# Dividing the attention probabilities by their sum on GpSimd before the value product, and forming that product with features on partitions, in a four-layer attention stack

## The chip, the cores and the metric

The kernel runs on all 8 cores of one Trainium2 chip. Each core works on its own 16 of 128 sequences and exchanges nothing with the others. The metric is device time in microseconds of the slowest core, median of several executions.

## The reference

The input is x, 128 sequences x 64 tokens x 128 features, and a context of the same shape. Four layers follow, each with a self attention and a cross attention (eight attention "sites", 0 to 7), 16 heads everywhere:

```python
scores = q @ k.T * dk ** -0.5          # masked in layers 0 and 1, causal in the self attentions of layers 0 to 2
attn = softmax(scores)                 # layer 1 (wide): rows with no valid key give 0
out = attn @ v                         # dk = 8, in layer 1 dk = 64
x = x + (out @ wo + bo)                # layer 0 has no wo
```

Layer norms stand around each site (after the addition in layers 0 and 1, before the projections in layers 2 and 3). Layers 0 to 2 end in a two-matrix feed-forward net (widths 128, 512, 512) and layer 3 in a mixture of 8 experts of width 512, each token taking the best two. All is float32. Sites 0 and 1 have no output projection; the six sites 2 to 7 have one. Sites 2 and 3 are the wide ones (16 heads x 64 features).

## The kernel before

**Tiling.** A core holds 1,024 tokens as 8 units (u) of 128 tokens, two sequences of 64 each; two units make a stream (s, 4 in all). Every site works through 8 units. Within a unit the scores are 128 tokens x 16 heads x 64 keys, so 128x1024 values.

**Order.** There is one list of steps, ORDER, written out by hand or by a planner ahead of time: tokens such as `scores:4.2` (site 4, stream 2) or `turn:4.5` (site 4, unit 5). Each engine walks the same list, executes its own share of every step and waits at semaphores where a step needs another engine. So each engine's queue is in order and fixed. `warm:n` makes TensorE do n matmuls of 128x256 bf16 whose output nobody reads; it keeps the engine busy at a place where it would wait.

**One unit of one site, by steps.** `scores`: TensorE fills PSUM `sc` (L732 wide, L760 narrow). `shift`: VectorE takes the largest score of each head (L1226) and subtracts it (L1230) into `probs`, a double buffer by u % 2; the subtraction waits for `turn` of unit u-2. `exp`: ScalarE, in place (L995). `turn`: TensorE transposes `probs` in 8 blocks of 128x128 (L782), so that keys are on partitions, and ScalarE copies them to `pT` (L1004). `pv`: product with the values. In narrow sites (L813) a 64-column slice of `pT` is the stationary operand and `v8`, two heads of 8 features and a column of ones each (18 columns), is the moving one; the result has tokens on partitions, and its ninth columns hold the sums. In wide sites (L799) both operands are 64x64, and the sums come from `sums` on VectorE (L1235). `scale`: VectorE takes the reciprocal (L1258, or L1242 and L1243) and multiplies the product, out of PSUM, into `att` (L1263 narrow, L1250 wide). `out_turn`: TensorE transposes `att` back so that features are on partitions (8 transposes L829 wide, one L834 narrow), and ScalarE copies it to `attT` (L1020). `residual`: TensorE multiplies by wo (L843, 8 chunks accumulated when wide, one when narrow), and `add` on VectorE adds it to the stream and takes statistics (L1275, L1093, L1094). GpSimd then does `rstd`, `norm` and `res` (L1394, L1395, L1418, L1438 to L1441) and half of the key masking of narrow sites (`k`, L1467). `norm_turn` transposes the normed tokens for the next projections. In sites 0 and 1 `scale` writes `scaled`, and no `out_turn` and no `residual` follow.

**Matmuls in the trace.** A float32 matmul of the program shows as two instructions in the trace, a transpose as one. So the 16 matmuls of a narrow `pv` are 32 rows of L813.

**PSUM ring.** All outputs but the scores go through four banks of `work`, taken in the order of the list.

**Weights.** All but half of the experts' weights fit at once; the experts' go over layer 1's place after its net is done. Site 4 reuses the buffer of the wide keys, so its keys wait until all scores of site 3 are done.

## Time and profile before

| | us |
|---|---|
| median of 3 executions | 617.0 |
| lowest and highest | 616.88, 695.52 |
| profiled execution, device time | 617.55 |
| its span on the slowest core (first to last instruction) | 615.8 |
| spans of the 8 cores | 610.9 to 615.8 |
| TensorE busy | 578.8 (94%) |
| VectorE busy | 440.6 (72%) |
| ScalarE busy | 335.9 (55%) |
| GpSimd busy | 216.3 (35%) |

The rows quoted further down name engines as PE (TensorE matmul), PEld (its weight load, which overlaps PE), DVE (VectorE), ACT (ScalarE), POOL (GpSimd). A time is in microseconds unless it says ns. A group's busy time counts overlapping instructions once, its mean is of one instruction from start to end, so a pipelined matmul's mean is longer than its share of the busy time. PEclk 1.00 is the full granted clock.

### The profile page before, as it was taken

How to read it: one execution, taken by the hardware profiler on the slowest of the kernel's cores; microseconds unless marked ns; L12 is line 12 of the kernel's file. 1: busy time of each engine (PE TensorE's matmuls, PEld its weight loads, DVE VectorE, ACT ScalarE, POOL GpSimd, SP SyncE). 2: the span in 40 equal slices, each digit the busy share in tenths (PEclk: the TensorE clock that was granted, in tenths of full speed). 3: DMA queues.
4: the chain of work that ended last, by engine and by line, in shares of the span. 5: the costliest groups of instructions: out<-in, count | busy, mean ns of one | idle time of the engine just before them, and what ended most of it. 6: DMA issues, size and time to landing. Idle time of an engine off the chain costs nothing.

```text
span 615.8 us, 18686 instructions; the slowest of 8 cores (610.9 to 615.8 us)
## 1 busy us (share of the span) xinstructions
PE 578.8 (94%) x7666; PEld 470.1 (76%) x7666; DVE 440.6 (72%) x999; ACT 335.9 (55%) x660; POOL 216.3 (35%) x323
## 2 busy tenths in 40 slices
PE   6869989999999999989999999999999899999998
PEld 3647667786977877867987668777777789899897
DVE  5968988988887797857768999968899843322122
ACT  2626675454434444425345545778888866544542
POOL 0234564551013200421689666647455211000000
PEclk9989999999999999999999999999999999999999
DMA  7960000000000000000004200000000000000001
GB/s 206 314 188 3 3 2 2 2 3 2 3 2 2 2 2 2 3 2 2 2 2 161 115 2 4 2 2 2 3 4 1 3 2 1 1 2 1 1 2 34
DMA packets 6259, 16.75 MB, mean 27 GB/s; under 512 B 1560, under 2 KB 4896, under 8 KB 5536
## 3 DMA queue, kind: packets, MB, share of 16 engines
q1 hardware_dynamic: 6176, 15.57, 8.0%
q8 instruction: 62, 1.02, 0.7%
q14 instruction: 21, 0.17, 0.1%
HBM read 15.04 MB, written 0.52 MB: 25 GB/s over the span
## 4 chain that ended last, share of the span: by engine, by line
PE 64%; DVE 18%; issue 8%; ACT 5%; POOL 4%; DMA 1%; SPq 0%; DVEq 0%; ACTq 0%; POOLq 0%
PE work L900 9%; PE work L675 9%; PE work L889 8%; PE work L843 6%; PE work L782 5%; DVE top L1226 5%; PE work L697 4%; PE work L799 3%; PE work L813 2%; PE sc L732 2%; PE work L829 2%; DVE probs L1230 2%; PE work L684 2%; DVE stat L1093 2%; PE sc L760 2%
## 5 line engine op out<-in xcount | busy, mean ns | idle before, releaser
L1004 ACT ACTIVATE pT<-work 128x512 f32<-128x512 f32 x128 | 69.3, 597 | 48.8 <-PE work L782 48.5
L1394 POOL TENSOR_SCALAR rstd<-stat 128x2 f32<-128x2 f32 x52 | 11.8, 228 | 225.8 <-DVE stat L1094 225.2
L1230 DVE TENSOR_TENSOR probs<-sc,top 128x1024 f32<-128x1024 f32 x64 | 78.4, 1224 | 7.0 <-PE work L782 4.9
L1047 ACT ACTIVATE hid_late<-work,col 128x256 f32<-128x256 f32 x144 | 60.4, 475 | 40.0 <-PE work L889 39.6
L1226 DVE TENSOR_REDUCE top<-sc 128x16 f32<-128x1024 f32 x64 | 77.8, 1216 | 4.6 <-PE sc L760 2.3
L782 PE MATMUL work<-const,probs 128*128 128x128 f32 x512 | 68.8, 278 | 8.5 <-issue 4.6
L995 ACT ACTIVATE probs<-probs 128x1024 f32<-128x1024 f32 x64 | 67.2, 1055 | 15.5 <-DVE probs L1230 15.2
L1418 POOL TENSOR_SCALAR normed<-raw,stat,rstd 128x128 f32<-128x128 f32 x88 | 70.0, 804 | 3.0
L782 PEld LDWEIGHTS work<-const,probs 128*128 128x128 f32 x512 | 56.8, 142 | 17.1 <-issue 13.2
L1377 DVE SCALAR_TENSOR_TENSOR raw<-work,gates,raw 128x128 f32<-128x128 f32 x64 | 22.4, 351 | 60.4 <-PE work L900 59.5
L900 PE MATMUL work<-w_sb,hid_late 128*128 128x128 f32 x512 | 60.9, 276 | 0.6 <-DVE raw L1377 0.6
L900 PEld LDWEIGHTS work<-w_sb,hid_late 128*128 128x128 f32 x512 | 59.4, 192 | 1.5 <-DVE raw L1377 0.8
L889 PE MATMUL work<-hT,w_sb 128*128 128x256 f32 x256 | 59.9, 382 | 0.7 <-ACT hid_late L1047 0.7
L813 PEld LDWEIGHTS work<-v,pT 128*64 128x64 f32 x1536 | 48.5, 138 | 8.7 <-issue 7.4
L813 PE MATMUL work<-v,pT 128*64 128x18 f32 x1536 | 52.0, 211 | 1.0 <-issue 0.6
L889 PEld LDWEIGHTS work<-hT,w_sb 128*128 128x128 f32 x256 | 46.5, 190 | 7.3 <-issue 1.1
L1020 ACT ACTIVATE attT<-work 128x512 f32<-128x512 f32 (+1 forms) x64 | 26.3, 438 | 45.5 <-PE work L829 33.8
L675 PE MATMUL work<-hT,w_sb 128*128 128x256 f32 x192 | 47.9, 381 | 0.2 <-DVE keys L1142 0.2
L843 PE MATMUL work<-w_sb,attT 128*128 128x128 f32 x320 | 46.3, 283 | 0.9 <-DVE raw L1275 0.5
L950 ACT ACTIVATE keys<-work,col 128x256 f32<-128x256 f32 x64 | 30.4, 475 | 28.5 <-PE work L675 28.3
L1142 DVE TENSOR_SCALAR keys<-work,col 128x256 f32<-128x256 f32 x64 | 30.6, 483 | 19.9 <-PE work L675 19.9
L843 PEld LDWEIGHTS work<-w_sb,attT 128*128 128x128 f32 x320 | 39.8, 191 | 6.2 <-issue 1.7
(141 smaller groups left out, 1015.0 us busy)
## 6 DMA issues: line engine op xcount, KB each, us to landing
w_sb<-weights SPq DMA_DIRECT2D x1, 4608.0 KB, 20.0
w_sb<-weights SPq DMA_DIRECT2D x2, 2048.0 KB, 12.9
row<-rows SPq DMA_DIRECT2D x1, 1344.0 KB, 9.7
w_sb<-weights SPq DMA_DIRECT2D x1, 1280.0 KB, 24.2
w_sb<-weights SPq DMA_DIRECT2D x1, 516.0 KB, 24.9
res<-x SPq DMA_DIRECT2D x4, 128.0 KB, 5.6
c_tok<-ctx SPq DMA_DIRECT2D x1, 512.0 KB, 12.2
bv_wide<-wide_bias SPq DMA_DIRECT2D x2, 256.0 KB, 20.7
```

Of the source, the lines that this page charges most:

```text
L675: nc.tensor.matmul(bank[:, 0:SW], W(f"w{name}{a}", c * P, P), src[:, cols], start=True, stop=True).then_inc(ring.filled(job), 1)
L782: i = nc.tensor.transpose(bank[:, c * P:(c + 1) * P], probs[:, u % 2, hp * P:(hp + 1) * P], ident)
L813: i = nc.tensor.matmul(bank[b * T:(b + 1) * T, hp * w:(hp + 1) * w], pT[:, u % 2, hp, b * T:(b + 1) * T], v8[:, (2 * (u % 4) + b) * HP + h ...
L843: i = nc.tensor.matmul(bank[:, 0:D], attT[:, c, :], W(f"wo{a}", c * D, D), start=c == 0, stop=c == chunks - 1)
L889: nc.tensor.matmul(bank[:, 0:SW], W(f"up_e{e}", f * P, P), hT[:, s * SW:(s + 1) * SW], start=True, stop=True).then_inc(ring.filled(job), 1)
L900: i = nc.tensor.matmul(bank[:, 0:D], hid(3, s)[:, f, j * P:(j + 1) * P], W(f"down_e{e}", f * D, D), start=f == 0, stop=f == FF // P - 1)
L995: nc.scalar.activation(probs[:, u % 2, :], probs[:, u % 2, :], ACT.Exp, scale=float(dk) ** -0.5).then_inc(exp_done, 1)
L1004: nc.scalar.activation(pT[:, u % 2, 4 * half:4 * half + 4, :], bank, ACT.Copy)\
L1047: nc.scalar.activation(hid(n if kind == "ffn_up" else 3, s)[:, f, :], bank[:, 0:SW], fn, bias=COL(bias, f)).then_inc(ring.read(job), 1)
L1226: link(nc.vector.tensor_reduce(top[:, u % 2, :].rearrange("p (g j) -> p g j", g=RG), S4, X_AXIS, ALU.max))
L1230: nc.vector.tensor_tensor(probs4, S4, top4, ALU.subtract).then_inc(scores_read, 1)
L1418: i = nc.gpsimd.tensor_scalar(normed[:, u, :], src[:, u, :], stat[:, u, 0:1], rstd[:, u:u + 1], ALU.subtract, ALU.mult)
```

## The change

For the six sites with a projection (2 to 7) the division moves ahead of the value product:

- `sums` now runs for all six sites on VectorE: the reduction over `probs`, the reciprocal, and in wide sites the factor for rows without a key.
- A new step `weigh` on GpSimd multiplies `probs` in place (128x1024 f32) by the reciprocals, broadcast over the keys. `turn` waits for it instead of for `exp`.
- `pv` has values stationary and `pT` moving, so features come out on partitions. Wide: `vW` 64x64 stationary, with the two sequences of a unit on crossed halves of the partitions. Narrow: `v32`, a new padded buffer (32 columns per pair of heads, zeros around), 32 columns stationary and 64 moving, four column groups, even and odd pairs accumulated.
- `scale` and `out_turn` are gone for these sites. A new step `att` on ScalarE copies the product from PSUM to the operand of `residual`.
- Wide `residual` takes 64 tokens at a time, the second sequence with a copy of wo whose halves are exchanged (`wx`, 2 x 1,024 more columns of weights). Narrow `residual` is as before, with `attT` double buffered.
- GpSimd clears `v32` once, at the start.
- ORDER is new as a whole. In it `warm` adds up to 302 matmuls where it was 122: 104 (before 89) ahead of `ffn_up:1.0`, of them 16 after the first `qk` (before none), and 198 (before 33) from `ffn_up:1.0` on, where sites 4 to 7 lie. Six `expert_up` and four `expert_down` steps (before five and four) stand ahead of `residual:7.7`, and three expert steps (before one) ahead of `shift:7.7`.

```diff
+                put(f"wx{a}", w)
...
+        v32 = sb("v32", [P, 16 + 2 * SB * HP * 32])
-        att = sb("att", [P, 2, H * DKB])
+        attW = attT[:].rearrange("p c t -> p (c t)").rearrange("p (b c t) -> p b c t", b=2, t=T)
...
                     elif kind == "turn":
-                        pe.wait_ge(exp_done, NU * a + u + 1)
+                        if SITES[a]["out"]:
+                            pe.wait_ge(weighed, WEIGH_N[(a, u)])
+                        else:
+                            pe.wait_ge(exp_done, NU * a + u + 1)
...
-                                for j in range(2):
-                                    keys = slice(j * T, (j + 1) * T)
-                                    for b in range(2):
-                                        i = nc.tensor.matmul(banks[j][b * T:(b + 1) * T, hp * DKB:(hp + 1) * DKB],
+                                for b in range(2):
+                                    for j in range(2):
+                                        keys, to = slice(j * T, (j + 1) * T), (j + b) % 2 * T
+                                        i = nc.tensor.matmul(banks[b][to:to + T, hp * T:(hp + 1) * T],
+                                                             vW[keys, 2 * (u % 2) + b, hp, :],
                                                              pT[keys, u % 2, hp, b * T:(b + 1) * T],
-                                                             vW[keys, 2 * (u % 2) + b, hp, :],
...
+                        elif SITES[a]["out"]:
+                            bank = ring.take(pe, step)
...
+                            for b in range(2):
+                                for odd in range(2):
+                                    for c in range(4):
+                                        hp = 2 * c + odd
+                                        lo = 16 + 32 * ((2 * (u % 4) + b) * HP + hp) - 16 * odd
+                                        i = nc.tensor.matmul(bank[32 * c:32 * c + 32, b * T:(b + 1) * T],
+                                                             v32[:, lo:lo + 32], pT[:, u % 2, hp, b * T:(b + 1) * T],
+                                                             start=odd == 0, stop=odd == 1, skip_group_check=True)
...
-                    elif kind == "out_turn":
...
-                                    i = nc.tensor.transpose(bank[:, c * P:(c + 1) * P],
-                                                            att[:, u % 2, hp * P:(hp + 1) * P], ident)
...
                     elif kind == "residual":
...
-                            i = nc.tensor.matmul(bank[:, 0:D], attT[:, c, :],
-                                                 W(f"wo{a}", c * D, D), start=c == 0, stop=c == chunks - 1)
+                            for c in range(HP):
+                                for b, w in enumerate(("wo", "wx")):
+                                    i = nc.tensor.matmul(bank[b * T:(b + 1) * T, 0:D], attW[:, b, c, :],
+                                                         W(f"{w}{a}", c * D, D), start=c == 0, stop=c == HP - 1,
+                                                         skip_group_check=True)
...
-                    elif kind == "out_turn":
+                    elif kind == "att":
...
+                                nc.scalar.activation(attW[:, b, :, :], bank, ACT.Copy).then_inc(ring.read(job), 1)
...
                     elif kind == "sums":
-                        link(nc.vector.tensor_reduce(den[:, u % 2, :], heads(probs[:, u % 2, :]), X_AXIS, ALU.add))
+                        link(nc.vector.tensor_reduce(den_u, heads(probs[:, u % 2, :]), X_AXIS, ALU.add))
+                        i = nc.vector.reciprocal(den_u, den_u)
+                        if SITES[a]["wide"]:
...
+                            i = nc.vector.tensor_scalar(den_u, den_u, some_key, None, ALU.mult)
+                        i.then_inc(den_done, 1)
                     elif kind == "scale":
-                        if SITES[a]["wide"]:
...
-                            for half in range(2):
...
-                                nc.vector.tensor_tensor(
-                                    att[:, u % 2, 512 * half:512 * half + 512].rearrange("p (h d) -> p h d", d=DKB),
...
+                nc.gpsimd.memset(v32[:], 0.0).then_inc(v32_zeroed, 1)
...
+                    elif kind == "weigh":
+                        a, u = step[1:]
...
+                        pool.wait_ge(den_done, WEIGH_N[(a, u)])
+                        P4 = probs[:, u % 2, :].rearrange("p (h k) -> p h k", k=T)
+                        r4 = den[:, u % 2, :].rearrange("p (h o) -> p h o", o=1).to_broadcast([P, H, T])
+                        nc.gpsimd.tensor_tensor(P4, P4, r4, ALU.mult).then_inc(weighed, 1)
```

## Rows read from the trace of the kernel before

**Rows 1.** The page's head: span and cores.

```profile
span 615.8 us, 18686 instructions; the slowest of 8 cores (610.9 to 615.8 us)
```

**Rows 2.** Busy time of each engine by stretch (us from the start).

```profile
core 5: us, PE busy (x) PEld busy (x) DVE busy (x) ACT busy (x) POOL busy (x), PEclk, DMA share, GB/s
0.00:136.00 136.00, 118.72 (x1737) 86.70 (x1741) 109.28 (x245) 73.56 (x143) 60.39 (x91) 0.99 0.27 82
136.00:288.00 152.00, 148.19 (x2370) 118.83 (x2360) 119.22 (x218) 65.99 (x121) 27.12 (x42) 1.00 0.01 2
288.00:321.00 33.00, 32.41 (x374) 26.48 (x372) 23.58 (x64) 13.87 (x29) 22.14 (x34) 1.00 0.01 2
321.00:360.00 39.00, 35.83 (x475) 27.89 (x461) 34.88 (x75) 18.95 (x35) 29.42 (x44) 1.00 0.30 109
360.00:405.00 45.00, 42.66 (x668) 33.65 (x668) 42.23 (x89) 31.71 (x60) 27.07 (x41) 1.00 0.01 2
405.00:420.00 15.00, 14.24 (x163) 12.55 (x162) 8.23 (x32) 10.44 (x22) 11.03 (x18) 1.00 0.00 1
420.00:486.00 66.00, 62.29 (x1001) 49.99 (x987) 60.30 (x113) 55.13 (x106) 34.12 (x49) 1.00 0.01 2
486.00:616.00 130.00, 124.43 (x936) 114.00 (x931) 42.81 (x168) 66.25 (x149) 5.03 (x8) 1.00 0.02 5
```

**Rows 3.** The chain that ended last, by line, from 136 to 288 us.

```profile
by line: PE work L675 27.5%; PE work L843 16.3%; PE work L697 14.2%; PE work L799 10.1%; PE work L829 8.3%; PE sc L732 8.2%; PE work L782 7.2%; PE sc L721 3.5%; issue 2.5%; PE work L613 1.3%; PE work L860 0.4%; PE work L852 0.4%
```

**Rows 4.** The same view from 420 to 486 us (the answer cuts the line).

```profile
by line: DVE top L1226 24.1%; issue 19.1%; DVE probs L1230 10.1%; PE work L782 8.6%; PE sc L760 5.9%; DVE v L1218 4.9%; DVE stat L1093 3.2%; DVE att L1263 3.2%; PE work L813 3.2%; DVE den L1258 2.8%; DVE raw L1275 2.7%; PE work L843 2.0%; A
```

**Rows 5.** Instruction groups on TensorE, shapes apart: busy us, mean ns of one.

```profile
L843 PE MATMUL work<-w_sb,attT 128*128 128x128 f32 x320 | 46.3, 283 | 0.9 <-DVE raw L1275 0.5 <-ACT attT L1020 0.4
L829 PE MATMUL work<-const,att 128*128 128x128 f32 x128 | 16.8, 274 | 0.0
L697 PE MATMUL work<-w_sb,hT 128*64 128x512 f32 x64 | 14.7, 600 | 0.0
L770 PE MATMUL work<-kT,first_q 128*32 128x64 f32 x64 | 2.7, 240 | 2.1 <-issue 2.1
```

**Rows 6.** L829 alone, from 136 to 288 us: PE busy, PEld busy.

```profile
136.00:288.00 152.00, 14.60 (x112) 12.58 (x112) 1.00 0.01 2
```

**Rows 7.** TensorE in order of time: start us, us, line, count.

```profile
19.81 1.47 PE L640 MATMUL work<-quad_rows 128*128 128x256 bf16 x12
...
370.30 1.11 PE L813 MATMUL work<-v,pT 128*64 128x18 f32 x32 [0.24 <-issue]
...
378.85 0.27 PE L834 MATMUL work<-const,att 128*128 128x128 f32 x1
```

**Rows 8.** Instruction groups on VectorE that the change touches.

```profile
L1250 DVE TENSOR_TENSOR att<-work,den 128x512 f32<-128x512 f32 x32 | 20.6, 687 | 9.6 <-PE work L799 9.4
L1235 DVE TENSOR_REDUCE den<-probs 128x16 f32<-128x1024 f32 x16 | 19.4, 1211 | 0.3
L1258 DVE RECIPROCAL den<-work 128x16 f32<-128x16 f32 x48 | 12.1, 252 | 1.9 <-PE work L813 1.2
L1263 DVE TENSOR_TENSOR att<-work,den 128x128 f32<-128x128 f32 x32 | 9.3, 291 | 1.1
L1242 DVE RECIPROCAL den<-den 128x16 f32<-128x16 f32 x16 | 3.8, 239 | 0.2
```

**Rows 9.** GpSimd's two-input operations of three sizes.

```profile
L1467 POOL TENSOR_TENSOR keys<-kT,const 128x512 f32<-128x512 f32 x24 | 25.4, 1057 | 41.1 <-ACT kT L960 29.0 <-ACT kT L958 11.5
L1438 POOL TENSOR_TENSOR res<-normed,row 128x256 f32<-128x256 f32 x24 | 17.5, 731 | 0.7
...
L1434 POOL TENSOR_TENSOR row<-row 128x128 f32<-128x128 f32 x3 | 1.4, 451 | 0.2
```

**Rows 10.** The in-place exponential on ScalarE, whole run.

```profile
L995 ACT ACTIVATE probs<-probs 128x1024 f32<-128x1024 f32 x64 | 67.2, 1055 | 15.5 <-DVE probs L1230 15.2
```

**Rows 11.** L1230 from 180 to 240 us.

```profile
L1230 DVE TENSOR_TENSOR probs<-sc,top 128x1024 f32<-128x1024 f32 x6 | 7.3, 1224 | 0.2
```

**Rows 12.** L1230 from 300 to 360 us.

```profile
L1230 DVE TENSOR_TENSOR probs<-sc,top 128x1024 f32<-128x1024 f32 x7 | 8.6, 1225 | 0.2
```

More of the change, by code:

```diff
@@ new lines @@
+ctx_norm:0 norm:3.0 pv:2.3 att:2.3 sums:2.5 turn:2.4 add:2.2 shift:2.6 v:2.2 residual:2.3 exp:2.6 add:2.3
+pv:2.4 sums:2.6 weigh:2.4 weigh:2.5 att:2.4 qk:3.0 res:2.3 turn:2.5 residual:2.4 exp:2.7 shift:2.7 weigh:2.6
+add:2.4 norm_turn:3.1 turn:2.6 att:2.5 rstd:3.1 sums:2.7 norm:3.1 weigh:2.7 exp:3.0 att:2.6 scores:3.0
+rstd:3.2 res:3.0 shift:3.0 weights:3 pv:2.5 v:2.3 sums:3.0 add:2.5 residual:2.5 ctx_stats:2 norm:3.2 res:3.1
+pv:2.6 qk:3.1 shift:3.1 turn:2.7 residual:2.6 res:3.2 exp:3.1 weigh:3.0 norm_turn:3.2 weigh:3.1 add:2.6
@@ new lines @@
+att:3.4 scores:3.3 shift:3.6 pv:3.4 shift:3.7 add:3.4 sums:3.6 weigh:3.6 turn:3.5 ctx_rstd:2 norm_turn:4.0
+residual:3.4 pv:3.5 v:3.3 weigh:3.7 residual:3.5 weights:2 rstd:4.2 exp:3.6 sums:3.7 res:4.1 att:3.5 exp:3.7
+ffn_up:1.0 turn:3.6 add:3.5 ffn_down:1.0 turn:3.7 norm:4.2 pv:3.6 res:4.2 rstd:5.0 pv:3.7 norm:5.0
+ffn_down:1.1 residual:3.6 res:5.0 rstd:4.3 ctx_stats:3 rstd:6.0 add:3.6 add:3.7 att:3.6 stats:6.0 norm:6.0
+att:3.7 norm_turn:4.1 rstd:5.1 residual:3.7 stats:6.1 norm:4.3 norm:5.1 ffn_up:1.1 ffn_down:1.2 ffn_down:1.3
@@ new lines @@
+exp:4.3 norm:5.3 q:4.2 att:4.1 sums:4.2 sums:4.3 res:5.3 residual:4.0 stats:6.6 stats:6.7 weigh:4.2 add:4.0
+rstd:6.3 weigh:4.3 v:4.2 pv:4.1 scores:4.2 shift:4.4 warm:8 turn:4.2 att:4.2 residual:4.1 warm:4 pv:4.2
+add:4.1 norm:6.3 res:6.1 rstd:7.0 norm:7.0 turn:4.3 warm:3 norm_turn:6.3 exp:4.4 att:4.3 shift:4.5 exp:4.5
+warm:5 k:4.3 sums:4.4 pv:4.3 q:4.3 v:4.3 norm_turn:7.0 residual:4.2 sums:4.5 weigh:4.4 k:5.0 scores:4.3
+res:7.0 add:4.2 turn:4.4 weigh:4.5 ctx_rstd:3 residual:4.3 shift:4.6 add:4.3 q:5.0 exp:4.6 pv:4.4 sums:4.6
@@ new lines @@
+att:4.4 warm:7 turn:4.5 residual:4.4 rstd:7.1 shift:4.7 res:6.2 att:4.5 add:4.4 norm:7.1 weigh:4.6 v:5.0
+res:6.3 pv:4.5 warm:2 residual:4.5 scores:5.0 exp:4.7 warm:13 turn:4.6 norm_turn:7.1 att:4.6 exp:5.0 sums:4.7
+warm:4 pv:4.6 turn:4.7 weigh:4.7 add:4.5 shift:5.0 shift:5.1 rstd:7.2 norm:7.2 exp:5.1 k:5.1 att:4.7 q:5.1
+sums:5.0 weigh:5.0 k:5.2 pv:4.7 weigh:5.1 v:5.1 residual:4.6 add:4.6 scores:5.1 residual:4.7 turn:5.0
+ctx_turn:7.1 sums:5.1 add:4.7 rstd:7.3 att:5.0 shift:5.2 warm:8 pv:5.0 norm:7.3 norm_turn:7.2 shift:5.3
@@ new lines @@
+add:5.0 ctx_turn:7.0 exp:5.2 residual:5.0 turn:5.1 q:5.2 sums:5.2 exp:5.3 pv:5.1 weigh:5.2 sums:5.3
+norm_turn:7.3 att:5.1 k:5.3 weigh:5.3 rstd:8.0 residual:5.1 norm:8.0 add:5.1 scores:5.2 exp:5.4 v:5.2
+shift:5.4 q:5.3 turn:5.2 res:7.1 res:8.0 turn:5.3 weigh:5.4 shift:5.5 att:5.2 sums:5.4 sums:5.5 weigh:5.5
+exp:5.5 warm:1 pv:5.2 warm:2 pv:5.3 rstd:8.1 add:5.2 norm:8.1 norm_turn:8.0 residual:5.2 add:5.3 scores:5.3
+residual:5.3 att:5.3 ffn_up:2.0 turn:5.4 shift:5.6 res:8.1 res:7.2 weigh:5.6 shift:5.7 turn:5.5 pv:5.4
@@ new lines @@
+sums:5.6 rstd:8.2 att:5.4 pv:5.5 res:7.3 add:5.4 add:5.5 exp:5.6 norm_turn:8.1 att:5.5 sums:5.7 residual:5.4
+exp:5.7 warm:14 residual:5.5 ffn_up:2.1 ffn_down:2.0 ffn_down:2.1 ffn_down:2.2 turn:5.6 v:5.3 weigh:5.7
+rstd:9.0 ffn_down:2.3 turn:5.7 pv:5.6 norm:9.0 add:5.6 att:5.6 norm_turn:9.0 rstd:9.1 norm:9.1 pv:5.7 att:5.7
+residual:5.6 k:6.0 v:6.0 norm_turn:9.1 weights:4 norm:8.2 rstd:8.3 residual:5.7 q:6.0 norm:8.3 k:6.1 add:5.7
+scores:6.0 norm_turn:8.2 q:6.1 ffn_up:2.2 norm_turn:8.3 ctx_norm:2 ctx_norm:3 shift:6.0 exp:6.0 shift:6.1
@@ new lines @@
+shift:6.5 turn:6.3 rstd:10.1 q:6.3 sums:6.4 pv:6.3 att:6.2 scores:6.3 sums:6.5 residual:6.2 residual:6.3
+exp:6.5 add:6.2 add:6.3 shift:6.6 res:9.3 shift:6.7 res:9.2 att:6.3 norm_turn:10.0 k:7.1 turn:6.4 warm:5
+turn:6.5 v:6.3 exp:6.6 pv:6.4 q:7.0 sums:6.6 pv:6.5 norm:10.1 att:6.4 add:6.4 residual:6.4 exp:6.7 res:10.0
+att:6.5 scores:7.0 sums:6.7 res:10.1 weigh:6.6 norm_turn:10.1 shift:7.0 weigh:6.7 warm:5 q:7.1 k:7.2 turn:6.6
+exp:7.0 warm:8 turn:6.7 pv:6.6 shift:7.1 add:6.5 k:7.3 sums:7.0 residual:6.5 att:6.6 pv:6.7 add:6.6
```

262 lines of the change are left out of this document (108 added, 154 removed).

## The prediction

> **What bounds the kernel now.** I read four views. First the page's head: the slowest core's span is 615.8 us and the other cores lie within 5 us of it, so one core stands for all [rows 1]. The profiled execution took 617.55 us, the median of the runs is 617.0, so changes worked out in the span can be added to 617.0.
>
> Second, busy time by stretch [rows 2]. I cut the span where a new kind of work begins: sites 0 and 1 and the first net (to 136 us), the wide sites 2 and 3 (to 288), the net of width 512 (to 321), site 4 (to 360), site 5 (to 405), the third net (to 420), sites 6 and 7 (to 486), experts (to the end). The reader should compare two columns. In the wide sites TensorE is busy 148.2 of 152 us and VectorE only 119.2. In sites 4 to 7 both are nearly full: VectorE 34.9 of 39, 42.2 of 45 and 60.3 of 66 us, TensorE 35.8, 42.7 and 62.3. In the experts TensorE is busy 124.4 of 130 us and VectorE a third of that.
>
> Third, the chain that ended last, in the two kinds of stretch. From 136 to 288 us it is TensorE alone, one line after the other, with the transposes L829 at 8.3% [rows 3]. From 420 to 486 us the largest shares are VectorE's: L1226 and L1230 make 34%, and L1218, L1093, L1263, L1258, L1275 another 17% [rows 4]. So a microsecond of TensorE is worth a microsecond in sites 2 and 3, and a microsecond of VectorE is worth one in sites 4 to 7. Fourth, the instruction groups give the prices.
>
> **TensorE in the wide sites: a gain.** `out_turn` goes away: 128 transposes in 16.8 us, 1.05 us a unit, 112 of them inside the TensorE-bound stretch with 14.6 us [rows 5, 6]. Wide `pv` keeps its count and its 64x64 shapes, so I price it at nothing. Wide `residual` turns 16 instructions of 128x128 into 32 of 128x64 with 128 columns moving. The nearest row is L697, also 128x64: 64 instructions of 512 columns in 14.7 us, 0.230 us apiece with a mean of 0.600 from start to end, so two run side by side [rows 5]. A quarter of the columns gives 0.057 us, 32 make 1.8 us. Before, 16 at 46.3/320 = 0.145 us make 2.3 us, a mean that also holds the lone pairs of narrow sites. Bounds are -0.5 us a unit (by these two) and +2.3 (if nothing overlaps). I take 0, since L697 overlaps. VectorE loses 20.6 us of L1250 there, which only adds slack; the reciprocals just move into `sums` [rows 8]. The stretch gains 14 us, with 0.6 us given back for the longer way through GpSimd, which the queued projections L675 and L697 cover [rows 3].
>
> **VectorE in sites 4 to 7: a loss.** Before, the sums of narrow sites came free, as a ninth column of the product. Now each of 32 units needs the reduction over 128x1024 (1.211 us, L1235) and a reciprocal (0.239, L1242). Gone are L1258 (0.252) and L1263 (0.291) [rows 8]. Net +0.91 us a unit, 29 us over the 32, in the stretches where VectorE is the fullest engine but one.
>
> **GpSimd: `weigh`.** Its 128x1024 multiply has no row. Two-input operations took 451 ns on 128 columns, 731 on 256 and 1057 on 512 [rows 9]. The first two give 2.2 ns a column, hence 2.4 us. L1467, which like `weigh` has one operand constant along the inner axis, gives (1057-170)/512 = 1.7 ns with 170 ns of fixed cost, hence 1.9 us. Bounds 1.9 and 2.4; I take 2.1. The Trainium skill, "GPSIMD Engine Reference", section 3.1 (Elementwise), states 4497 ns for 2048 columns against 2293 on VectorE and calls VectorE the rule for such work; my estimate from that page is 2.25 us for 1024, which would put the sum below about 1 us higher. In the wide sites this hides: POOL is busy 27 of 152 us [rows 2], and 14 x 2.1 = 29 more fit. In site 4 it does not: 29.4 + 8 x 2.1 = 46 us against a stretch of 39 and against VectorE's 34.9 + 7.3 = 42. `rstd`, `norm`, `res`, the key masks and `weigh` stand in one in-order queue there, so a late `weigh` also holds the next stream's norm. In site 5 GpSimd gets 27.1 + 16.8 = 44 us, in sites 6 and 7 34.1 + 33.6 = 68, both below VectorE. The buffer loop (subtract 1.22, exp 1.06, sum and reciprocal 1.45, `weigh` 2.1, turn about 1.1, together 7 us for two alternating buffers [rows 8, 10, 11]) is 3.5 us a unit, below VectorE's 60.3/16 + 0.9 = 4.7.
>
> **TensorE in sites 4 to 7: hidden.** Narrow `pv` was 32 instructions in 1.11 us [rows 7]. The nearest for the new shape is L770, 32 columns stationary, 64 moving: 64 in 2.7 us, 0.042 apiece with the tails of its eight small groups in it [rows 5]. So 32 cost at most 1.35 us and, at the pitch of a longer run, perhaps 0.6. The transpose L834 took 0.27 us [rows 7]. 165 more `warm` matmuls at 1.47/12 = 0.12 us [rows 7] are 20 us. That leaves TensorE fuller by at most 20 us and, with 0.4 + 0.15 us a unit saved, by 3; VectorE's and GpSimd's waits hide either. If this cover fails, the warm-ups cost at most those 20 us. `att` on ScalarE replaces L1020 with the same shapes: nothing. Clearing `v32` on GpSimd and the 1 MB of extra weights come in the first microseconds, long before use: nothing.
>
> **The sum.**
> - To 136 us: 15 more warm-ups, +2.
> - Wide sites: -14.
> - Net of width 512: two units of L829, four `weigh`s (22.1 + 8.4 = 31 us on GpSimd, in 33): -1.
> - Site 4, GpSimd 46 us plus 1 of waiting: 47 for 39, +8.
> - Site 5, VectorE 42.2 + 7.3 = 49.5, at 97% busy (it was 94%; TensorE no longer competes): 51 for 45, +6.
> - Third net: VectorE was idle for 6.8 of 15 us and takes in the sums of four late units of site 5: -4.
> - Sites 6 and 7: 60.3 + 14.6 = 75, at 97%: 77 for 66, +11.
> - Experts: one or two more steps, some 1.9 us each, lie under site 7: -3.
>
> Together +5: 617 + 5 = 622 us. I chose 97%, the largest free choice; before's 91 to 94% is in a rival.
>
> **The rivals.**
> *Slower: the two serial engines hold one another.* `sums` must wait for `exp`, `weigh` for `sums`, `turn` for `weigh`, and VectorE's next subtraction for `turn`, all in fixed queues. For it speaks that before, with an easier chain, VectorE reached 91% in sites 6 and 7 [rows 2]. With those shares and `weigh` at 2.4 us: site 4 (48.5/0.95) +12, site 5 +8, sites 6 and 7 (75/0.914) +16, wide only -12, rest +1: 617 + 25 = 642 us, from 629 up. It decides once the wait between `sums` and `turn` is over about 3 us a unit. Chance 0.24.
> *Faster: the gain stays and the sums fill gaps.* VectorE is idle for 29 of the 198 us from 288 to 486 [rows 2]. If the new order leaves it 4%, (169 + 29)/0.96 = 207, +9 for the four stretches. With all of L829 (-17) and 9 us of TensorE time freed in sites 6 and 7 filled with experts: 617 - 17 = 600 us, from 605 down. Against it: gaps in the nets are there because TensorE works for them. Chance 0.20.
> *The engines block each other's memory port.* If VectorE stood still during half of each of 32 `weigh`s, 32 x 1.05 = +34 us, 656. Against it: L1230 took 1224 ns where GpSimd was hardly busy and 1225 where it was three quarters busy [rows 11, 12]. The Trainium skill, "SBUF — State Buffer", section "SBUF: two separate sides", has the shared pair blocked only against VectorE operations with two SBUF inputs or in a two-port mode; these rows agree. Chance 0.03.
> *The half-width residual matmuls do not overlap.* 16 x 2.3 = +37 in the wide sites, 659 us. L697 speaks against. Chance 0.03.
>
> **How the numbers follow.** The forecast has 0.50. A measurement of this kernel tells about 2% from no change, 12.3 us, so the bounds are 604.7 and 629.3. Faster: 0.20. Slower: 0.24 + 0.03 + 0.03 = 0.30. Same: 0.50. The forecast's own range is 608 to 629 (wide gain 12 to 17, `weigh` 1.9 to 2.4, busy share 93 to 99%). For 8 in 10 I go into both neighbours: 602 to 640.
>
> **What the new profile would show.** L829, L834, L1250 and L1263 gone, L1235 48 times at 1.21 us. `weigh` 48 times at 1.9 to 2.4 us; over 2.6 the slow rival wins. The wide stretch, from the first L1226 of site 2 to the last of site 3, done in about 138 us where they took 152. In sites 4 to 7 VectorE over 95% busy and TensorE idle or in L640; if VectorE is under 92% busy there and waits for TensorE's L782, the slow rival holds. Sites 6 and 7 in some 77 us. L1230 still 1.22 us. I am wrong if the wide stretch doesn't shrink (then a price on TensorE, or the way over GpSimd, was missed), or if sites 4 to 7 grow by under 10 us (then VectorE was not their bound).

## The result, and the profile after

| | us | against the kernel before |
|---|---|---|
| before, median beside it | 616.9 | |
| changed, median | 636.0 (633.5 to 637.4) | 1.0306 [1.0264, 1.0349] |
| changed, profiled execution: span | 634.9 | +19.1 |

The changed kernel is 3.1% slower, about 19 us. The forecast was 622, within 602 to 640, in the case "within 2%". The time lies in the range but in another case. Some executions of every kernel here run several per cent longer, with one die at a lower clock; all ratios leave them out.

The page of the changed kernel, head and busy times, answers to [rows 1]:

```profile
span 634.9 us, 19157 instructions; the slowest of 8 cores (628.9 to 634.9 us)
## 1 busy us (share of the span) xinstructions
PE 577.4 (91%) x7942; PEld 455.2 (72%) x7942; DVE 450.5 (71%) x967; ACT 344.6 (54%) x664; POOL 308.5 (49%) x372
```

TensorE was busy as long as before (578.8), but 41.7 us of it is now in warm-ups (L641), where it was 18.1 (L640). VectorE has 10 us more, GpSimd 92 us more. To see where the 19 us came, both kernels have to be cut at the same events. My cuts of [rows 2] weren't such events: site 2 in truth begins at 113 us, not at 136. The next two fences are cut where each site's first maximum is taken on VectorE (L1226 before, L1238 after), and at the last maximum of site 7. Their rows are sites 2, 3 with the second net, 4, 5 with the third net, 6, 7, and the tail of experts.

Busy time by stretch, kernel before:

```profile
core 5: us, PE busy (x) PEld busy (x) DVE busy (x) ACT busy (x) POOL busy (x), PEclk, DMA share, GB/s
113.30:204.50 91.20, 89.66 (x1385) 69.55 (x1382) 75.57 (x142) 41.39 (x78) 27.59 (x42) 1.00 0.01 2
204.50:321.70 117.20, 113.75 (x1689) 92.66 (x1689) 87.48 (x182) 49.69 (x93) 39.44 (x61) 1.00 0.01 2
321.70:365.00 43.30, 40.03 (x537) 30.80 (x536) 38.92 (x82) 22.81 (x42) 33.53 (x50) 1.00 0.27 99
365.00:420.40 55.40, 52.34 (x752) 42.81 (x750) 46.10 (x111) 38.28 (x74) 33.77 (x51) 1.00 0.01 2
420.40:452.30 31.90, 30.43 (x474) 24.52 (x475) 28.94 (x53) 27.64 (x53) 17.82 (x26) 1.00 0.01 3
452.30:482.60 30.30, 29.15 (x495) 23.82 (x493) 28.65 (x59) 24.10 (x47) 13.72 (x21) 1.00 0.01 2
482.60:615.80 133.20, 126.79 (x950) 115.64 (x948) 45.25 (x170) 69.64 (x155) 7.21 (x11) 1.00 0.02 5
```

The same events in the changed kernel:

```profile
core 1: us, PE busy (x) PEld busy (x) DVE busy (x) ACT busy (x) POOL busy (x), PEclk, DMA share, GB/s
113.60:202.20 88.60, 82.00 (x1353) 63.24 (x1353) 69.52 (x133) 41.23 (x75) 39.03 (x46) 1.00 0.01 2
202.20:318.20 116.00, 108.97 (x1854) 84.91 (x1855) 76.03 (x157) 50.21 (x93) 56.65 (x72) 1.00 0.01 3
318.20:369.30 51.10, 46.81 (x615) 33.22 (x614) 48.41 (x92) 23.32 (x43) 48.58 (x60) 1.00 0.23 84
369.30:428.20 58.90, 50.28 (x731) 37.14 (x730) 49.22 (x99) 37.37 (x71) 46.42 (x54) 0.94 0.01 2
428.20:469.90 41.70, 35.70 (x538) 27.03 (x537) 38.86 (x65) 34.24 (x64) 35.65 (x39) 1.00 0.01 2
469.90:510.20 40.30, 36.35 (x594) 28.05 (x593) 37.86 (x78) 27.03 (x51) 25.98 (x26) 1.00 0.01 2
510.20:634.90 124.70, 118.53 (x868) 109.19 (x866) 41.69 (x145) 67.06 (x147) 9.54 (x11) 1.00 0.02 5
```

| stretch | before | after | difference | forecast |
|---|---|---|---|---|
| to the start of site 2 | 113.3 | 113.6 | +0.3 | +2 |
| sites 2 and 3, second net | 208.4 | 204.6 | -3.8 | -15 |
| site 4 | 43.3 | 51.1 | +7.8 | +8 |
| site 5, third net | 55.4 | 58.9 | +3.5 | +2 |
| sites 6 and 7 | 62.2 | 82.0 | +19.8 | +11 |
| tail of experts | 133.2 | 124.7 | -8.5 | -3 |
| sum | 615.8 | 634.9 | +19.1 | +5 |

The reader should see two things. In the wide sites TensorE's busy time fell by 12.4 us (203.4 to 191.0), yet the stretch fell by 3.8, for its idle time rose from 5.0 to 13.6. From site 4 to the last maximum of site 7 the time rose from 160.9 to 192.0 us and VectorE's busy time from 142.6 to 174.4: +31.1 beside +31.8. Part of this isn't lost: expert work was moved forward out of the tail, which gave 8.5 us back.

The wide stretch can be split at the last maximum of site 3. Up to there it went from 174.9 to 167.0 us (-7.9, with TensorE's work down by 15.6), and from there to site 4 from 33.5 to 37.6 (+4.1, with TensorE's work up by 3.2), as the new list puts more work behind that point. The prediction had 152 us for sites 2 and 3, since it began them at 136.

The other cores agree. Sites 4, 6 and 7 and the tail took the same on all eight within 0.2 us, before and after. The cores differ in when site 2 begins (108.6 to 115.0 us after, 110.2 to 113.5 before), by up to 3 us in the wide stretch, which by the medians of the eight cores fell by 2.6 us (207.3 to 204.7), and in site 5, where the clock differs (next section but one).

The instruction groups of the changed kernel, shapes apart, which answer to [rows 5, 8, 9, 10]:

```profile
L1429 POOL TENSOR_TENSOR probs<-probs,den 128x1024 f32<-128x1024 f32 x48 | 91.1, 1902 | 82.9 <-DVE den L1254 57.3 <-DVE den L1249 25.6
L1248 DVE TENSOR_REDUCE den<-probs 128x16 f32<-128x1024 f32 x48 | 57.8, 1205 | 7.2 <-ACT probs L999 6.7
L1249 DVE RECIPROCAL den<-den 128x16 f32<-128x16 f32 x48 | 12.1, 253 | 1.7
L1242 DVE TENSOR_TENSOR probs<-sc,top 128x1024 f32<-128x1024 f32 x64 | 78.4, 1225 | 5.4 <-PE work L786 3.4
L843 PE MATMUL work<-w_sb,attT 128*64 128x128 f32 x512 | 31.3, 275 | 0.4 <-ACT attT L1027 0.3
L803 PE MATMUL work<-pT,vW 64*64 64x64 f32 x1024 | 20.0, 221 | 8.6 <-issue 8.5
L818 PE MATMUL work<-pT,v 128*32 128x64 f32 x1024 | 21.8, 227 | 3.3 <-ACT attT L1031 1.6 <-ACT pT L1008 1.4
```

The prices are near the working: `weigh` 1.90 us (1.9 to 2.4 given), the sums 1.21, the wide residual 31.3 us for 16 units where a unit of 16 full-width matmuls took 2.0 (so zero, as taken), narrow `pv` 21.8/32 = 0.68 us a unit (0.6 to 1.35 given). What failed is what the time does with them.

The chain that ended last, by line, from 428.2 to 510.2 us (sites 6 and 7) answers to [rows 4] (the line is cut at its end):

```profile
by line: POOL probs L1429 11.5%; DVE probs L1242 10.2%; DVE top L1238 10.0%; DVE den L1248 9.9%; issue 8.4%; ACT L1057 4.7%; DVE v L1230 4.5%; POOL res L1450 3.4%; ACT hid_late L1057 3.3%; PE work L818 3.0%; PE work L786 2.7%; DVE stat L110
```

Before, VectorE's maximum and subtraction led it with 34%. Now `weigh` is the largest share and the sums stand beside the other two: the chain runs through both serial engines.

One entry has nothing to do with either. "ACT L1057" without a tile is ScalarE loading the table for the activation of the third net and the experts, 1.28 us each time; L926 loads the exponential's back. One of them:

```profile
498.67 1.28 ACT L1057 ACT_TABLE_LOAD   x1 [0.90 <-PE work L893]
```

In the stretch of sites 6 and 7 six such loads start, where two started before, because the new list puts a step of the third net between exponentials of site 6 and more expert steps between those of site 7. Four of the six lie in the chain; the three at L1057 are its 4.7%.

### The profile page after: what moved, and what is told of

Same layout as the page of the kernel before. It is cut to its first block, busy times and chain, and to the rows that moved or that the text cites. A ratio compares the mean times of both kernels' runs of the same rounds, so it can differ in the third digit from the quotient of the medians.

```text
span 634.9 us, 19157 instructions; the slowest of 8 cores (628.9 to 634.9 us)
## 1 busy us (share of the span) xinstructions
PE 577.4 (91%) x7942; PEld 455.2 (72%) x7942; DVE 450.5 (71%) x967; ACT 344.6 (54%) x664; POOL 308.5 (49%) x372
## 4 chain that ended last, share of the span: by engine, by line
PE 56%; DVE 21%; POOL 9%; issue 7%; ACT 6%; DMA 1%; SPq 0%; DVEq 0%; ACTq 0%; POOLq 0%
PE work L904 9%; PE work L676 9%; PE work L893 8%; PE work L843 4%; DVE top L1238 4%; PE work L698 4%; PE work L786 4%; DVE probs L1242 4%; DVE den L1248 3%; PE work L803 3%; POOL probs L1429 2%; POOL normed L1420 2%; PE work L685 2%; PE sc L733 2%; ACT L1057 2%
## 5 line engine op out<-in xcount | busy, mean ns | idle before, releaser
L1429 POOL TENSOR_TENSOR probs<-probs,den 128x1024 f32<-128x1024 f32 x48 | 91.1, 1902 | 82.9 <-DVE den L1254 57.3
L1238 DVE TENSOR_REDUCE top<-sc 128x16 f32<-128x1024 f32 x64 | 77.4, 1210 | 11.6 <-PE sc L733 6.1
L1242 DVE TENSOR_TENSOR probs<-sc,top 128x1024 f32<-128x1024 f32 x64 | 78.4, 1225 | 5.4 <-PE work L786 3.4
L1057 ACT ACTIVATE hid_late<-work,col 128x256 f32<-128x256 f32 x144 | 60.0, 477 | 37.8 <-PE work L893 36.8
L999 ACT ACTIVATE probs<-probs 128x1024 f32<-128x1024 f32 x64 | 67.5, 1058 | 16.8 <-DVE probs L1242 16.3
L786 PE MATMUL work<-const,probs 128*128 128x128 f32 x512 | 68.7, 278 | 6.8 <-POOL probs L1429 2.8
L786 PEld LDWEIGHTS work<-const,probs 128*128 128x128 f32 x512 | 57.0, 142 | 17.0 <-POOL probs L1429 9.8
L1248 DVE TENSOR_REDUCE den<-probs 128x16 f32<-128x1024 f32 x48 | 57.8, 1205 | 7.2 <-ACT probs L999 6.7
L893 PEld LDWEIGHTS work<-hT,w_sb 128*128 128x128 f32 x256 | 46.5, 190 | 9.1 <-issue 3.4
L676 PE MATMUL work<-hT,w_sb 128*128 128x256 f32 x192 | 48.4, 384 | 1.8 <-DVE keys L1152 1.8
L641 PE MATMUL work<-quad_rows 128*128 128x256 bf16 x302 | 41.7, 280 | 1.0 <-ACT kT L964 0.7
L676 PEld LDWEIGHTS work<-hT,w_sb 128*128 128x128 f32 x192 | 35.3, 190 | 8.6 <-DVE keys L1152 2.4
L1027 ACT ACTIVATE attT<-work 128x512 f32<-128x512 f32 x32 | 17.5, 596 | 43.5 <-PE work L803 34.1
```

Of the source, the lines that this page charges most:

```text
L676: nc.tensor.matmul(bank[:, 0:SW], W(f"w{name}{a}", c * P, P), src[:, cols], start=True, stop=True).then_inc(ring.filled(job), 1)
L786: i = nc.tensor.transpose(bank[:, c * P:(c + 1) * P], probs[:, u % 2, hp * P:(hp + 1) * P], ident)
L893: nc.tensor.matmul(bank[:, 0:SW], W(f"up_e{e}", f * P, P), hT[:, s * SW:(s + 1) * SW], start=True, stop=True).then_inc(ring.filled(job), 1)
L999: nc.scalar.activation(probs[:, u % 2, :], probs[:, u % 2, :], ACT.Exp, scale=float(dk) ** -0.5).then_inc(exp_done, 1)
L1057: nc.scalar.activation(hid(n if kind == "ffn_up" else 3, s)[:, f, :], bank[:, 0:SW], fn, bias=COL(bias, f)).then_inc(ring.read(job), 1)
L1238: link(nc.vector.tensor_reduce(top[:, u % 2, :].rearrange("p (g j) -> p g j", g=RG), S4, X_AXIS, ALU.max))
```

## The experiments

Time lost against before is given as (ratio - 1) x 617, so that the changed kernel stands at +18.9 us. The intervals are 1 to 3 us to either side, so most pairs of these kernels differ for certain only from 3 to 4 us on. Kernels whose stand-ins change the result are read for their time alone. The theories: **A**, VectorE's added sums set the time of sites 4 to 7; **B**, the chain through both serial engines sets it; **C**, the length of `weigh` costs the wide sites their gain; **D**, against it, TensorE's "issue" gaps and the new list do; **E**, TensorE's queue with its warm-ups sets sites 4 to 7; **F**, the fixed list holds the time whatever engine is relieved; **G**, VectorE's load is the cause and the fixed list hid its relief; **H**, something else in the new scheme is.

**1. Short sums in the narrow sites** (e1).

```diff
-                        link(nc.vector.tensor_reduce(den_u, heads(probs[:, u % 2, :]), X_AXIS, ALU.add))
+                        if SITES[a]["wide"]:
+                            link(nc.vector.tensor_reduce(den_u, heads(probs[:, u % 2, :]), X_AXIS, ALU.add))
+                        else:
+                            link(nc.vector.tensor_scalar(den_u, top[:, u % 2, :], 0.0, 64.0, ALU.mult, ALU.add))
```

> The changed kernel with one edit: in sites 4 to 7 the reduction of 128x1024 in `sums` (1.205 us) is replaced by an instruction on 128x16 that writes the constant 64 (its output is not the reference's); waits, `weigh` and the list stay. Theory A, VectorE's own added work sets sites 4 to 7 (93 to 95% busy there): 32 x about 1.0 us go, 605 us (600 to 612). Theory B, the longer chain of waits sums, weigh, turn sets them, VectorE's load doesn't: only the latency of 1 us in one of several overlapping units goes, 620 to 630 us.

Measured: 634.1 us, 1.0282 [1.0244, 1.0321], +17.4. Neither number came: the relief is 1.5 us, within the noise. Sites 4 to 7 took 187.0 us instead of 192.0. But the stand-in wasn't small always. VectorE and GpSimd in order of time in that kernel (start us, us):

```profile
442.76 0.25 DVE L1252 RECIPROCAL den<-den 128x16 f32<-128x16 f32 x1
444.02 1.70 DVE L1251 TENSOR_SCALAR den<-top 128x16 f32<-128x16 f32 x1 [1.02 <-ACT probs L999]
445.76 0.25 DVE L1252 RECIPROCAL den<-den 128x16 f32<-128x16 f32 x1
...
443.79 1.90 POOL L1432 TENSOR_TENSOR probs<-probs,den 128x1024 f32<-128x1024 f32 x1
446.09 1.90 POOL L1432 TENSOR_TENSOR probs<-probs,den 128x1024 f32<-128x1024 f32 x1 [0.40 <-DVE den L1252]
```

An operation on 16 columns, whose shortest took 0.11 us, took 1.70 and ended as the `weigh` beside it ended. So this stand-in brought a new effect with it (last section), and experiment 5 repeats it with another.

**2 and 3. `weigh` on 4 of 64 keys of each head,** in the narrow sites (e2), then in the wide ones (e3; the second has the condition without `not`):

```diff
-                        nc.gpsimd.tensor_tensor(P4, P4, r4, ALU.mult).then_inc(weighed, 1)
+                        n_ = 4 if not SITES[a]["wide"] else T
+                        nc.gpsimd.tensor_tensor(P4[:, :, 0:n_], P4[:, :, 0:n_], r4[:, :, 0:n_], ALU.mult).then_inc(weighed, 1)
```

> The changed kernel with one edit: in sites 4 to 7 `weigh` multiplies 4 of 64 keys per head (128x64) instead of all, so the other probabilities stay undivided (output not the reference's). 1.9 us of GpSimd becomes about 0.3. Theory A (VectorE's load): within 5 us of the changed kernel, 631 to 636 us. Theory B (the chain over GpSimd): 32 x up to 1.6 us, at least 15 us less, 605 to 621 us.

> The changed kernel with `weigh` reduced to 4 of 64 keys in sites 2 and 3 only (output not the reference's). TensorE idled 13.6 us between the first scores of site 2 and those of site 4, before 5.0. Theory C, this idle time is the wait for the way over GpSimd: 6 to 10 us less, 626 to 630 us. Rival D, it is the new list and TensorE's own issue gaps, and the 1.9 us are hidden: within 2 us, 634 to 638 us.

The narrow one has no ratio; its profiled execution took 634.8 us, in A's range, with a span of 633.0, and its sites 4 to 7 took 189.0, 3 us less for 47 us of GpSimd work taken out. Theory B in its simple form, that `weigh`'s length alone is what costs, falls. The wide one: 633.9 us, 1.0275 [1.0245, 1.0305], +17.0; the wide stretch took 202.5 us instead of 204.6. C falls too: the length of `weigh` explains at most 2 of the 11 us that the wide sites missed. That is about what D named (634 to 638); what the gaps are is in the next section.

**4. The change in the wide sites alone** (h1). Sites 4 to 7 have the old code and, from `norm_turn:4.1` on, the old list but for the steps that the new part had already taken. Two places of the edit:

```diff
-                        if SITES[a]["out"]:
+                        if SITES[a]["wide"]:
                             pe.wait_ge(weighed, WEIGH_N[(a, u)])
...
-                                dst = v32[ps, 16:].rearrange("p (x c) -> p x c", c=32)[:, records, half * DK:half * DK + DK]
+                                dst = v8[ps, records, half * (DK + 1):half * (DK + 1) + DK]
```

> The change made in the wide sites 2 and 3 alone: new list up to the first norm of site 4, from there the steps, the list and the code of the kernel before (`v8`, `scale`, one transpose per unit). Output is the reference's. If the two halves of the change add up as the traces show them: 617 minus about 4 us in the wide sites, 613 us (611 to 615). Rival: the wide half alone loses too, since its gain showed only because work was pushed into later stretches: 617 us or more.

Measured: 614.9 us, 0.9958 [0.9938, 0.9979], -2.6 us. As forecast (611 to 615), and 0.4% better than the kernel before. So the change splits: -2.6 us with the wide half, and by difference +21.5 for the narrow half with its list. Busy time by stretch, wide sites with the second net, then sites 4 to 7:

```profile
core 3: us, PE busy (x) PEld busy (x) DVE busy (x) ACT busy (x) POOL busy (x), PEclk, DMA share, GB/s
112.70:320.20 207.50, 194.09 (x3205) 150.55 (x3202) 145.95 (x291) 91.00 (x168) 95.67 (x117) 0.98 0.01 2
320.20:480.70 160.50, 152.05 (x2254) 122.20 (x2253) 142.49 (x304) 112.59 (x214) 98.93 (x146) 1.00 0.08 28
```

The idle time of TensorE in the wide stretch, 13.4 us, is here too, so it belongs to the wide half. The stretch is only 0.9 us shorter than before on this core, whose clock was 0.98 there.

**5. The late warm-ups removed** (e4), all 198 from `ffn_up:1.0` on; one line of the list:

```diff
-ffn_up:1.3 res:5.2 ffn_down:1.6 ffn_down:1.7 warm:4 norm_turn:6.1 exp:4.0 warm:5 k:4.1 q:4.1 v:4.1 exp:4.1
+ffn_up:1.3 res:5.2 ffn_down:1.6 ffn_down:1.7 norm_turn:6.1 exp:4.0 k:4.1 q:4.1 v:4.1 exp:4.1
```

> The changed kernel without the 198 `warm` matmuls from `ffn_up:1.0` on. Theory E, TensorE's own queue sets part of sites 4 to 7, with the warm-ups in it: up to 198 x 0.12 = 24 us less, 612 to 630 us, if the clock holds. Theory A or B (VectorE or GpSimd): the warm-ups lie in waits, 632 to 637 us. If the granted clock falls below 0.95 in sites 4 to 7, more than 637.

Measured: 639.9 us, 1.0345 [1.0295, 1.0394], +21.3: not faster, and 2.4 us slower is within the noise. E falls. Sites 4 and 5 in that kernel:

```profile
319.60:371.90 52.30, 38.58 (x525) 26.71 (x524) 48.47 (x91) 22.93 (x42) 48.57 (x60) 0.95 0.24 82
371.90:430.80 58.90, 48.64 (x708) 37.79 (x707) 49.27 (x100) 37.82 (x71) 46.52 (x54) 0.90 0.01 2
```

The granted clock is 0.95 and 0.90 where it was 1.00 and 0.94. The warm-ups are no cost in sum; whether they hide in waits or pay for themselves by the clock isn't separated.

**6. Short sums again, by a stand-in that isn't held** (e5): a reduction over 64 constant columns in place of 1,024.

```diff
-                        link(nc.vector.tensor_reduce(den_u, heads(probs[:, u % 2, :]), X_AXIS, ALU.add))
+                        if SITES[a]["wide"]:
+                            link(nc.vector.tensor_reduce(den_u, heads(probs[:, u % 2, :]), X_AXIS, ALU.add))
+                        else:
+                            link(nc.vector.tensor_reduce(den_u, K("iota").rearrange("p (h k) -> p h k", k=4), X_AXIS, ALU.add))
```

> As e1, but the stand-in for the reduction is itself a reduction, over 128x64 constants (about 0.22 us): e1's stand-in, a 128x16 operation from SBUF to SBUF, took up to 1.77 us while GpSimd ran `weigh`, so e1 did not relieve VectorE of all it was meant to. Output not the reference's. Theory A (VectorE's load): 32 x 1.0 us less, 602 to 612 us. Theory F, a list of steps that fixes the order so that no one engine's relief shows: within 6 us of the changed kernel, 630 to 637 us.

Measured: ratio 1.0243 [1.0198, 1.0289], +15.0. It cost 209 ns each. VectorE's busy time in sites 4 to 7 fell from 174.4 to 146.0 us, the stretch from 192.0 to 185.6. So 28 us of VectorE work gone bring 6 us there and 3.9 in all, just clear of the noise. A's range (602 to 612) is missed by 20 us, F's (630 to 637) came.

**7. Both stand-ins, 2 and 6, in one kernel** (e6).

```diff
+                            link(nc.vector.tensor_reduce(den_u, K("iota").rearrange("p (h k) -> p h k", k=4), X_AXIS, ALU.add))
...
+                        n_ = 4 if not SITES[a]["wide"] else T
```

> e5's stand-in for the sums and e2's short `weigh` together in sites 4 to 7: both of the change's additions there are nearly free (output not the reference's). If VectorE and GpSimd set these sites by turns: 617 us or less (the level before). Theory F (the list, with TensorE's queue): still over 624 us.

Measured: 628.1 us, 1.0169 [1.0133, 1.0205], +10.4, in F's range. Sites 4 to 7 of it:

```profile
core 4: us, PE busy (x) PEld busy (x) DVE busy (x) ACT busy (x) POOL busy (x), PEclk, DMA share, GB/s
318.50:501.20 182.70, 164.52 (x2472) 126.28 (x2470) 144.92 (x329) 121.12 (x226) 108.83 (x177) 0.98 0.07 25
```

VectorE has 144.9 us of work there (142.6 before), GpSimd 108.8 (98.9), and still the stretch takes 182.7 us where it took 160.9. Some 8.5 of these 21.8 us are the expert work moved forward, as in the changed kernel. What VectorE waits for in that stretch (us in total, times, longest):

```profile
DVE raw L1278 <- PE work L848: 7.5, 9, 2.0
DVE probs L1242 <- PE work L786: 4.9, 4, 2.9
DVE v L1230 <- PE work L706: 4.6, 6, 2.0
DVE den L1251 <- ACT probs L999: 4.2, 6, 1.1
DVE top L1238 <- PE sc L761: 2.8, 3, 1.7
DVE raw L1304 <- PE work L864: 2.7, 3, 2.2
```

VectorE stands idle for 37.8 us of this stretch, where it was 17.6 in the changed kernel and 18.3 before. The time that the sums left became waiting, for TensorE's residual, transposes and values and for the exponential, spread over many places.

**8. Both stand-ins without the late warm-ups** (e7). Edits 5 and 7 together:

```diff
-ffn_up:1.3 res:5.2 ffn_down:1.6 ffn_down:1.7 warm:4 norm_turn:6.1 exp:4.0 warm:5 k:4.1 q:4.1 v:4.1 exp:4.1
+ffn_up:1.3 res:5.2 ffn_down:1.6 ffn_down:1.7 norm_turn:6.1 exp:4.0 k:4.1 q:4.1 v:4.1 exp:4.1
```

> e6 and e4 together. Theory E: e6 minus up to 24 us, below 612 us. If warm-ups only fill waits: the same as e6 within 3 us, or more if the granted clock falls.

Measured: 631.3 us, 1.0239 [1.0191, 1.0287], +14.7. It is 4.3 us slower than experiment 7, so E falls again. Even with both serial engines relieved, the warm-ups aren't what fills the time; the clock of sites 4 to 7 fell from 0.98 to 0.95.

**9 to 11. The same stand-ins with the list rearranged** for their durations: 6 again (e8), 2 again (e9), 7 again (e10). The neighbourhood of `scores:6.1` in the last:

```diff
-scores:6.1 q:6.2 weigh:6.1 turn:6.0 k:6.2 shift:6.3 exp:6.2 att:6.0 warm:7 turn:6.1 rstd:9.3 norm:9.3 sums:6.2
+scores:6.1 ffn_down:2.6 sums:6.1 exp:6.1 ffn_down:2.7 norm_turn:9.2 shift:6.2 turn:6.0 shift:6.3 q:6.2 norm:9.3
```

> e5 (sums nearly free in sites 4 to 7) with its list of steps from `ffn_up:1.0` on rearranged to suit the shorter operation; the same steps and warm-ups. In the fixed list e5 was only some 4 us faster than the changed kernel. Theory G, VectorE's added load is the cause and the fixed list hid its relief: 6 us or more below e5, so under 626 us. Rival H, something else in the new scheme holds sites 4 to 7: within 3 us of e5.

> e2 (`weigh` nearly free in sites 4 to 7) with its list rearranged in the same way. Theory G: GpSimd's time is not what sets these sites, so within 4 us of e2, 630 to 635 us. If the way over GpSimd is the cause: under 626 us.

> e6 (both nearly free) with its list rearranged in the same way. Theory G: 615 to 622 us, near the level before, since with both additions free sites 4 to 7 have less work on every engine than before. Rival H: 625 us or more, as in the fixed list (628).

| list | sums short | `weigh` short | both short |
|---|---|---|---|
| as in the change | +15.0 | (no ratio) | +10.4 |
| rearranged | +10.9, 1.0177 [1.0146, 1.0209] | +23.6, 1.0383 [1.0353, 1.0412] | +7.5, 1.0121 [1.0092, 1.015] |

None of the three came as forecast. The short sums (e8, about 628) miss G (under 626) and stand at the edge of H (4.1 us below e5 by the ratios, where 3 were allowed); the short `weigh` (e9, 639.6) is slower than both of its ranges; both together (e10, about 624.5) miss G (615 to 622) and stand just under H (625 or more). With its list rearranged, taking the sums away brings 18.9 - 10.9 = 8.0 us instead of 3.9, both 11.4 instead of 8.5. A short `weigh` alone made it 4.7 us slower than the change itself, so a rearranged list isn't a better list as such.

**12. The wide-only kernel of experiment 4 with its list rearranged** (h2), no work changed:

```diff
-scores:6.1 exp:6.1 turn:6.0 shift:6.2 norm_turn:9.2 shift:6.3 norm:9.2 turn:6.1 q:6.2 exp:6.2 scale:6.0 rstd:9.3
+scores:6.1 norm_turn:9.2 scale:6.0 turn:6.0 res:9.0 turn:6.1 pv:6.0 rstd:9.3 exp:6.2 scale:6.1 q:6.2 k:6.2 norm:9.3
```

> h1 (the change in the wide sites alone, output the reference's) with its whole list rearranged. h1 freed TensorE of 12 us of work and gained 2 to 3; if the rest is lost to places where the list lets TensorE wait, 607 to 613 us. If it is lost to the operations' own latencies, 614 to 616 us.

Measured: 619.3 us, 1.0047 [1.0029, 1.0065], 5.5 us slower than experiment 4 with the same work, outside both ranges. So the order alone is worth 5 us in this kernel, and a difference of that size can't be put down to an engine.

The new narrow code under the old order of sites 4 to 7, and the old code under the new order, were not run. So the +21.5 of the narrow half holds its code and its order together.

## Why the prediction was right or wrong

**The sum of the prediction said +5, the kernel gave +19.** In the table above the forecast's largest miss is the wide sites (11 us), the second sites 6 and 7 with the tail (+8 given, +11.3 measured). The range held the time only because it reached into the slow rival; the likeliest case, within 2%, didn't come.

**Wide sites, -14 (-15 with the net): the failed step.** Its prices were right: the transposes are gone (16.8 us), the half-width residual cost nothing more. TensorE's busy time fell by 12.4: less 16.8 and 1.0 for the transposes and the residual, plus 1.6 for 13 more warm-ups, and the rest in small rises of other groups. What failed is the sentence that only 0.6 us is given back because TensorE's queued projections cover the longer way: 8.6 us of new idle time came in its place. What TensorE waited for in the wide sites and the net, before (us in total, times, longest):

```profile
PE work L799 <- issue: 3.7, 4, 1.7
PE sc L751 <- POOL keys L1467: 0.4, 1, 0.4
```

and after:

```profile
PE work L803 <- issue: 8.5, 7, 1.6
PE work L676 <- DVE keys L1152: 1.8, 1, 1.8
PE work L614 <- ACT attT L1027: 0.8, 1, 0.8
PE work L856 <- ACT attT L1027: 0.8, 1, 0.8
```

Over half of the new idle time (4.8 of 8.6 us) stands at the value product and is "issue": the trace shows nothing that the engine waits for. Such a gap lies within the 64 matmuls of one unit:

```profile
225.20 0.88 PE L803 MATMUL work<-pT,vW 64*64 64x64 f32 x43
227.43 0.57 PE L803 MATMUL work<-pT,vW 64*64 64x64 f32 x21 [1.35 <-issue]
```

They exist before the change (four, 3.7 us), they are seven after it, and a short `weigh` in the wide sites left nearly the whole time as it was (experiment 3).

Their places tell more. Number TensorE's rows of the trace by their start: matmuls, weight loads and its semaphore instructions together. On core 1 of the changed kernel the gaps over 0.9 us at L803 stand before rows 3516, 3771, 5820, 6587, 7355 and 8379. The distances are 255, 2049, 767, 768 and 1024, that is 1, 8, 3, 3 and 4 times 256, give or take one. The other cores have them at these same rows, all or all but the last, or at rows eight lower on the two cores whose traces have eight records fewer. The kernels of experiments 3, 4, 7, 11 and 12 have theirs at no other rows than these. Before the change they stand at 5052 and, on four cores, at 7868: eleven times 256 apart, and the first of them six times 256 behind 3516. So the gaps hang on the position in TensorE's own instruction stream and not on another engine, and they cost time where such a position falls among the small matmuls of a wide value product: at most twice before, six times after. That is an accident of the list, which a price per instruction doesn't see. What the chip does at these positions the traces don't show.

The rest is ordinary hand-offs, a late key or a late copy, which the stretch had hardly any of when TensorE was 98% busy. I had taken the busy time removed as time gained; only 3.8 of 12.4 us was.

**VectorE in sites 4 to 7: sized rightly, then misread.** The added work was right (29 us given, 31.8 measured, of which some 3.6 is work that the tail lost). The stretches grew by as much as VectorE's work. The 97% busy share that I chose for site 5 and for sites 6 and 7 didn't come: in sites 6 and 7 it is 93.6% (76.7/82.0), where it was 92.6% (57.6/62.2), and over sites 4 to 7 with the third net 90.8%, where it was 88.6%. The third net didn't take the sums in: VectorE's idle time in site 5 with that net was 9.3 us and is 9.7. Site 4's +8 was measured as +7.8, but the busy times there are 48.6 us for GpSimd and 48.4 for VectorE, for which I had 42. GpSimd wasn't alone the bound, and so the good number is partly luck.

**Site 5 and the clock, a term that the sum lacks.** Site 5 with the net was given +2 and measured +3.5. TensorE's granted clock in it was 1.00 before on seven cores (55.5 us) and 0.97 on one (56.8). In the changed kernel it is 0.97 on six cores (57.1 to 57.6 us) and 0.94 on two (58.3 and 59.0). On the slowest core, in steps of 7 us (columns as in the stretch views):

```profile
390.00:397.00 7.00, 4.41 (x68) 3.25 (x52) 6.82 (x14) 2.32 (x4) 6.50 (x7) 1.00 0.00 1
397.00:404.00 7.00, 6.79 (x108) 4.32 (x107) 5.17 (x9) 3.56 (x8) 6.94 (x7) 0.51 0.01 4
```

TensorE was busy for 4.4 of 7 us, and then worked at about half the full clock, the lower of its two levels. By those rows, 1.3 us for a fall of 0.03, an estimate is that some 2.6 of the slowest core's 3.5 us go with the clock and not with VectorE.

But the reason, "VectorE is the bound", isn't what the experiments showed. Taking its sums out brought 3.9 us, or 8.0 with a rearranged list, of 21.5. Taking both additions out brought 8.5 or 11.4. Some 10 us of the narrow half (7.5 + 2.6) remain with VectorE and GpSimd nearly as loaded as before. So the rise of the stretch by the same 31 us as VectorE's work doesn't show VectorE to be its cause; coincidence, or a list fitted to that work, would give it too.

**The rivals.** The slow one, two serial engines that hold one another in fixed queues, named 642 us, from 629 up, and is nearest by size. Its place is supported, since the chain of sites 6 and 7 runs through both `weigh` and the sums, and relieving both brings more than either (8.5 against 3.9 us for the sums, 11.4 against 8.0 with a new list, differences at the edge of the noise). Its condition came too: from the end of a unit's reciprocal to its first transpose the changed kernel takes 3.7 us on average in sites 4 to 7 (4.0, 4.3, 2.7 and 3.8 by site, core 1), where the rival asked for over about 3. Its price isn't: it took `weigh` at 2.4 us, and it was 1.90, and of its two signs one came by the letter (VectorE at 90.8%, under 92) while VectorE waited for L786, the transposes' new line, for only 2.2 us there. The fast one (-17 and filled gaps) fell at both ends. The half-width residual overlaps (31.3 us where not overlapping would have made 69), and L1242 took 1225 ns as before, so the memory-port rival fell for the operations it was priced on. TensorE's narrow price and the warm-ups: the cover was as claimed, and without the warm-ups the kernel isn't faster (experiment 5) or is slower (experiment 8).

**What stays open.** What makes the last 10 us of the narrow half, with both additions nearly free. Three candidates remain, and no run separates them: the order as such (experiment 12 shows it worth 5 us in another of these kernels), the longer way from exponential to transpose, which has two hand-offs more, and the four more table loads on ScalarE in sites 6 and 7, 4 x 1.28 = 5.1 us, which the kernels of experiments 7 and 11 still have.
